# Steps added ahead of waiting TensorE instructions, and a fourth step of lag in the top-k pipeline of a four-layer transformer kernel

## What was changed

The streams get more steps, and they are placed anew. An empty step goes ahead of the transpose of the normalized tile in R; the gate and the key-value projections become two steps; the cross-attention's output matmul, in rounds 2 and 4, becomes a step before that round's scores, with ScalarE's copy of it ahead of the next exponentials. The copies of the conditioning vector and the context (`condB`, `ctxb`) are made at the query projection of the pair before (new helper `set_batch`). In layer 1 the scores start one step earlier, the transposes come four steps behind instead of three, the buffer `e` has five tiles instead of four, and a step follows the MLP's output matmul. The positions of M change.

```diff
@@ -102,7 +102,7 @@
...
 
 LOADS = 2
-LAG = 3
+LAG = 4
 TAIL = LAG + 1
@@ -130,7 +130,7 @@
...
 def scores_at(i):
 
-    return [j for j in ((0, 1) if i == 0 else (i + 1,)) if j < G * TT]
+    return [i + 1] if i + 1 < G * TT else []
 
@@ -141,13 +141,15 @@
...
 def r_uses(l, b):
 
-    yield [("S", ("gate",)), ("S", ("kv",))]
+    yield [("S", ("gate",))]
+    yield [("S", ("kv",))]
     yield from out_proj_uses()
+    yield []
     yield []
...
     yield [("S", ("q",))]
     if l == 1:
-        for i in range(G * TT + TAIL + 1):
+        for i in range(-1, G * TT + TAIL + 1):
             fills = [("S", ("ts", j)) for j in scores_at(i)]
@@ -158,6 +160,8 @@
...
         yield [("S", ("cT", i)) for i in range(2)]
         for r in range(HG + 1):
+            if r in (2, 4):
+                yield []
             yield (([("S", ("co", r // 2 - 1))] if r in (2, 4) else []) +
@@ -173,6 +177,8 @@
...
             yield []
     yield [("S", ("m2",))]
+    if l == 1:
+        yield []
 
@@ -214,10 +220,9 @@
...
     if which == "M":
         if lb[0] != 1:
-            return spread(n, 0.0, 0.42)
-        base = spread(n - 4, 0.0, 0.42)
-        first = n - 4 - 5
-        return sorted(base + [at + 0.012 for at in base[first:first + 4]])
+            return spread(n, 0.02, 0.43)
+        base = spread(n - 5, 0.03, 0.44)
+        return sorted(base + [at + 0.012 for at in base[-5:]])
     if which == "Y":
@@ -349,7 +354,7 @@
...
         pt = sb("pt", [P, 2 * HG * N])
         ptc = sb("ptc", [P, 2 * HG * N])
-        e = sb("e", [P, 4 * HG * LC])
+        e = sb("e", [P, 5 * HG * LC])
         top = sb("top", [P, 2 * HG * 8])
@@ -867,6 +872,7 @@
...
             def norm_T(which, l, b, ready, src):
                 yield
+                yield
                 turn_z((which, l, b, "nT"), l, b, ready, 0, src)
@@ -987,7 +995,6 @@
...
                 yield from out_proj("M", l, b, 1, oec, ("R", l, b, "to" if l == 1 else "co", 1), wcproj[:, :],
                                     by_steps if l == 1 else by_heads, mon, moT)
-                yield
                 yield from norm_T("M", l, b, mz_ready, mon)
@@ -1095,10 +1104,10 @@
...
 
             def rest(l, b):
-                for _ in range(1 + 4 + 3):
+                for _ in range(2 + 4 + 4):
                     yield
                 if l == 1:
-                    for i in range(G * TT + TAIL + 1):
+                    for i in range(-1, G * TT + TAIL + 1):
                         for j in scores_at(i):
@@ -1141,9 +1150,14 @@
...
                     yield
                     for r in range(HG + 1):
+                        if r in (2, 4):
+                            yield
+                        if r == 2 and before(l, b):
+                            act.wait_ge(*is_full("M", *before(l, b), "ot", TT // 2 - 1))
+                        if r in (2, 4):
+                            k = r // 2 - 1
+                            copy(oec[:, k * N:(k + 1) * N], ("R", l, b, "co", k))
                         if r < HG:
-                            if r == 2:
-                                act.wait_ge(*is_full("R", l, b, "co", 0))
                             for p in range(2):
@@ -1151,11 +1165,6 @@
...
                                 act.activation(ptc[0:LC, o_p:o_p + 2 * N], bank_of(*key)[0:LC, :], ACT.Exp,
                                                scale=SCALE, bias=by).then_inc(*emptied(*key))
-                        if r == 2 and before(l, b):
-                            act.wait_ge(*is_full("M", *before(l, b), "ot", TT // 2 - 1))
-                        if r in (2, 4):
-                            k = r // 2 - 1
-                            copy(oec[:, k * N:(k + 1) * N], ("R", l, b, "co", k))
                         yield
@@ -1315,13 +1327,15 @@
...
                 yield
                 yield
+                yield
                 if l == 1:
+                    yield
                     for i in range(G * TT + TAIL + 1):
                         if i < G * TT:
                             pool.wait_ge(top_ready.sem, top_ready.value(l, b, i + 1))
-                            if i >= 4:
-                                pool.wait_ge(*is_full("R", l, b, "tt", i - 4))
-                            e4 = e[:, (i % 4) * HG * LC:(i % 4 + 1) * HG * LC].rearrange("p (h k) -> p h k", h=HG)
+                            if i >= 5:
+                                pool.wait_ge(*is_full("R", l, b, "tt", i - 5))
+                            e4 = e[:, (i % 5) * HG * LC:(i % 5 + 1) * HG * LC].rearrange("p (h k) -> p h k", h=HG)
                             m4 = top[:, (i % 2) * HG * 8:(i % 2 + 1) * HG * 8:8]
@@ -1331,7 +1345,7 @@
...
                         yield
                 else:
-                    for i in range(2 * TT + 1 + HG + 1):
+                    for i in range(2 * TT + 1 + HG + 3):
                         if i == 2 * TT:
@@ -1349,7 +1363,7 @@
...
                 yield
                 yield
-                for _ in range((8 if l == 1 else 2) + 1):
+                for _ in range(10 if l == 1 else 3):
                     yield
@@ -1644,8 +1658,7 @@
...
                     dve.tensor_scalar(src[:, t * P:(t + 1) * P], xtile(b, t), mv_[:, 2 * t:2 * t + 1],
                                       rstd_[:, t:t + 1], ALU.subtract, ALU.mult).then_inc(z_.sem, 1)
-                if which == "M":
-                    yield
+                yield
                 key = (which, l, b, "nT")
@@ -1690,6 +1703,13 @@
...
                 dve.wait_ge(*is_read(*key))
 
+            def set_batch(l, b):
+
+                src = condT if l == 3 else scondT
+                dve.tensor_copy(condB[:, :], src[:, b:b + 1].broadcast_to([P, P]))
+                src = zctxT if l == 0 else ctxT
+                dve.tensor_copy(ctxb[:, :], src[:, b * LC:(b + 1) * LC]).then_inc(batch_set.sem, 1)
+
             def rest(l, b):
@@ -1754,10 +1775,8 @@
...
                        .then_inc(smask_set, 1)
                     dve.wait_ge(smask_set, 1)
-                src = condT if l == 3 else scondT
-                dve.tensor_copy(condB[:, :], src[:, b:b + 1].broadcast_to([P, P]))
-                src = zctxT if l == 0 else ctxT
-                dve.tensor_copy(ctxb[:, :], src[:, b * LC:(b + 1) * LC]).then_inc(batch_set.sem, 1)
+                if (l, b) == SEQ[0]:
+                    set_batch(l, b)
 
@@ -1812,6 +1832,8 @@
...
                 key = ("R", l, b, "q")
                 dve.wait_ge(*is_full(*key))
+                if before(l, b, -1):
+                    set_batch(*before(l, b, -1))
                 if l == 3:
@@ -1828,7 +1850,7 @@
...
                         maxima(bank_of(*key), LC, cmx[:, o:o + 2 * HG]).then_inc(*emptied(*key))
                         yield
-                    for _ in range(1 + HG + 1):
+                    for _ in range(1 + HG + 3):
                         yield
```

More of the change, by code:

```diff
@@ L941, in topk_attention @@
                             for h in range(HG):
-                                o = (j % 4 * HG + h) * LC
+                                o = (j % 5 * HG + h) * LC
                                 mm = pe.transpose(pair[0:LC, h * P:(h + 1) * P], e[:, o:o + LC], ident[:, :])
@@ L1110, in rest @@
                             act.wait_ge(centred.sem, centred.value(l, b, j + 1))
-                            ein = e[:, (j % 4) * HG * LC:(j % 4 + 1) * HG * LC]
+                            ein = e[:, (j % 5) * HG * LC:(j % 5 + 1) * HG * LC]
                             act.activation(ein, ein, ACT.Exp, scale=SCALE).then_inc(exp_ready.sem, 1)
@@ L1739, in top_k @@
                             dve.wait_ge(exp_ready.sem, exp_ready.value(l, b, j + 1))
-                            ej = e[:, (j % 4) * HG * LC:(j % 4 + 1) * HG * LC]
+                            ej = e[:, (j % 5) * HG * LC:(j % 5 + 1) * HG * LC]
                             dve.scalar_tensor_tensor(out=ej, in0=spick[:, (j % 3) * HG * LC:(j % 3 + 1) * HG * LC],
```

## What the kernel has to compute

```python
h = _ln(x) * (1 + sc_msa) + sh_msa
h = _self_attn(h, w_qkv, b_qkv, w_so, b_so)
x = x + h * g_msa
h = _ln(x) * (1 + sc_mca) + sh_mca
h = _topk_cross_attn(h, context, w_q, b_q, w_kv, b_kv, w_co, b_co)
x = x + h * g_mca
h = _ln(x) * (1 + sc_mlp) + sh_mlp
h = _swiglu(h, w_m1, b_m1, w_m2, b_m2)
x = x + h * g_mlp
...
# _topk_cross_attn
scores = jnp.einsum('bqhd,bkhd->bhqk', q, k) / jnp.sqrt(jnp.float32(D)).astype(h.dtype)
top_s, top_i = jax.lax.top_k(scores, TOPK)
attn = jax.nn.softmax(top_s, axis=-1)
vg = jnp.take_along_axis(v_bh[:, :, None, :, :], top_i[..., None], axis=3)
o = jnp.einsum('bhqk,bhqkd->bqhd', attn, vg).reshape(B, L, C)
```

## Where the time went without the edit

| | before |
|---|---|
| time, median of 3 runs | 1863.61 us (1862.02 to 1863.94) |
| time of the profiled execution | 1863.14 us |
| span of the profile | 1861.1 us |
| mean granted TensorE clock | 0.862 |
| TensorE (PE) busy | 1496.5 us, 80% |
| VectorE (DVE) busy | 1206.5 us, 65% |
| ScalarE (ACT) busy | 780.6 us, 42% |
| GpSimd (POOL) busy | 317.5 us, 17% |
| chain that ended last | PE 51%, DVE 28%, ACT 13%, issue 5% |

### Profiler output for the unedited kernel

How to read it: one execution, slowest core, us unless ns; L and a number is a source line. 1 busy time by engine, 2 the same in 40 slices (tenths; PEclk the granted TensorE clock), 3 DMA queues, 4 the chain that set the end, 5 groups by cost and what they waited for, 6 DMA issues and landing times.

```text
span 1861.1 us, 25833 instructions
## 1 busy us (share of the span) xinstructions
PE 1496.5 (80%) x9244; PEld 638.0 (34%) x9278; DVE 1206.5 (65%) x4079; ACT 780.6 (42%) x940; POOL 317.5 (17%) x397
## 2 busy tenths in 40 slices
PE   4877988887877777777778887888889898998976
PEld 3112232333434444343333323333332332323243
DVE  5978766534247788889798777667567665664141
ACT  0053545463224334143454553545444344455513
POOL 2001111112121323212212111021212102101020
PEclk8588889898888788687896997989999898999987
DMA  6102010000000001001002010020100102000000
GB/s 215 51 3 54 18 37 1 3 1 1 10 1 28 1 1 42 11 1 52 3 1 53 33 33 21 1 54 1 54 1 17 38 1 54 1 1 9 6 6 6
DMA packets 23367, 42.93 MB, mean 23 GB/s; under 512 B 5883, under 2 KB 16187, under 8 KB 22856
## 3 DMA queue, kind: packets, MB, share of 16 engines
q1 hardware_dynamic: 22664, 36.17, 7.1%
q10 hardware_dynamic: 576, 5.11, 0.7%
HBM read 30.18 MB, written 11.08 MB: 22 GB/s over the span
## 4 chain that ended last, share of the span: by engine, by line
PE 51%; DVE 28%; ACT 13%; issue 5%; POOL 1%; DMA 1%; SPq 1%; DVEq 0%; ACTq 0%; POOLq 0%
DVE mx L1591 7%; PE ps L837 7%; ACT ptc L1152 5%; PE ps L820 4%; PE ps L1011 4%; PE ps L728 4%; PE ps L998 3%; PE ps L825 3%; PE ps L913 3%; PE ps L924 2%; ACT pt L1084 2%; DVE ps L1588 2%; PE ps L851 2%; PE ps L665 2%; PE ps L678 2%
## 5 line engine op out<-in xcount | busy, mean ns | idle before, releaser
L1084 ACT ACTIVATE pt<-ps 128x1024 f32<-128x1024 f32 x384 | 386.7, 1023 | 433.7 <-PE ps L820 263.4
L1591 DVE TENSOR_REDUCE mx<-ps 128x1 f32<-128x512 f32 x512 | 322.1, 681 | 84.0 <-PE ps L728 82.4
L728 PE MATMUL ps<-kstack,qstack 48*128 48x512 bf16 x768 | 230.2, 442 | 48.3 <-DVE mx L1591 25.1
L1588 DVE CUSTOM_DVE_ANT_0 ps<-ps,smask 128x512 f32<-128x512 f32 x256 | 171.5, 713 | 76.9 <-PE ps L728 76.5
L837 PE MATMUL ps<-pt,vs 128*18 128x512 f32 x1536 | 216.2, 637 | 0.4 <-ACT pt L1084 0.4
L820 PE MATMUL ps<-qstack,kstack 51*128 51x512 bf16 x768 | 170.2, 412 | 43.2 <-ACT pt L1084 14.2
L728 PEld LDWEIGHTS ps<-kstack,qstack 48*128 48x128 bf16 x768 | 52.3, 95 | 266.1 <-issue 127.8
L1613 DVE TENSOR_REDUCE cmx<-ps 128x8 f32<-128x616 f32 x96 | 75.9, 795 | 76.5 <-PE ps L889 38.1
L1661 DVE RECIPROCAL mrden<-ps 128x32 f32<-128x32 f32 x32 | 11.3, 354 | 144.0 <-PE ps L851 144.0
L1689 DVE TENSOR_TENSOR x<-ps,x 128x512 f32<-128x512 f32 x48 | 33.1, 690 | 108.2 <-PE ps L1011 82.4
L924 PE MATMUL ps<-e,kwide 64*77 64x512 f32 x384 | 93.4, 604 | 3.8 <-ACT ptc L1152 2.4
(11 more groups left out here) (244 smaller groups left out, 2426.0 us busy)
## 6 DMA issues: line engine op xcount, KB each, us to landing
qk_parts<-split SPq DMA_DIRECT2D x72, 128.0 KB, 2.4
qstack<-qk_parts SPq DMA_DIRECT2D x48, 96.0 KB
kstack<-qk_parts SPq DMA_DIRECT2D x48, 96.0 KB
qstack<-qk_parts SPq DMA_DIRECT2D x48, 64.0 KB
kstack<-qk_parts SPq DMA_DIRECT2D x48, 64.0 KB
w<-in_w ACTq DMA_DIRECT2D x1, 1856.0 KB, 10.1
w<-in_w ACTq DMA_DIRECT2D x1, 1728.0 KB, 14.0
qstack<-qk_parts SPq DMA_DIRECT2D x48, 32.0 KB
```

The costliest lines, as they stand in the source:

```text
L728: pe.matmul(take(*key)[:, :], qstack[r:r + STACK_Q, j * N + t * P:j * N + (t + 1) * P], kstack[r:r + STACK_Q, j * N:(j + 1) * N], start=Tr ...
L1084: act.activation(pt[:, o_p:o_p + 2 * N], bank_of(*key)[:, :], ACT.Exp, scale=SCALE)\
L1588: dve.tensor_tensor_reduce(bank[:, :], bank[:, :], smask[:, t * N:(t + 1) * N], 1.0, TAKEN, ALU.add, ALU.max, m1).then_inc(*emptied(*key))
L1591: dve.tensor_reduce(m1, bank[:, :], AX_X, ALU.max).then_inc(*emptied(*key))
```

## Timing with the edit

The kernel now needs 3.2% less time.

| | before | changed |
|---|---|---|
| time, median | 1862.82 us (1861.46 to 1863.94, 4 runs) | 1803.45 us (1795.22 to 1813.68, 4 runs) |
| ratio | | 0.9682, 95% interval 0.9644 to 0.972 |
| profiled execution: time, span | 1863.14, 1861.1 us | 1795.22, 1793.3 us |
| TensorE busy, and the rest of the span | 1496.5, 364.6 us | 1481.5, 311.8 us |
| mean granted TensorE clock | 0.862 | 0.878 |

The change took 3.2% off. The profiled execution of the changed kernel is the shortest of its four; they spread over 18 us, with mean granted clocks of 0.878, 0.871, 0.875 and 0.867 at 1795.22, 1804.92, 1801.99 and 1813.68 us. So the two profiles differ by 67.8 us where the medians differ by 59.4 us.

The account below looks back on a forecast made before the run. TensorE, busy 80% of the span, was taken to set most of the end, with VectorE nearly full in layer 1. Savings of 45 us less 17 us given back made 1863.6 - 28 = 1835.6 us, between 1812 and 1864.

Parts of the forecast that it names:

- its term of 15 us: Gate matmuls behind the copies of the conditioning: moving the copies into the batch before saves 15 of 20.6 us.
- The normalization wait: Transposes of the normalized tile behind VectorE: 15 us saved, one step covering about 2 us of a several-us chain.
- The cross-attention's output step: Cross-attention values behind ScalarE's exponentials: 10 of 20.1 us saved, because the next exponentials then compete with the copy.
- The longer lag in layer 1: Top-k transposes behind the selection: 5 of 28.8 us saved, as the wait comes back as one for scores.
- The 17 us that the prediction gave back: Layer 1's later drain in four batches, displaced steps of other streams and growing waits such as row maxima: 17 us lost.

## Afterwards

### Why the prediction was wrong

The forecast was 1836 us, 28 us below the kernel before, with 1812 us as the lowest value of its range. The kernel took 1803.45 us, 59 us less. The direction was right and the size was off by half, and one step of the sum failed outright.

**The largest single cause of the measured gain is one of the smaller edits: the copies of the conditioning vector and of the context, made by VectorE one batch ahead, so that TensorE's gate matmuls at the head of each pipeline body no longer wait for them.** On the kernel before, this edit alone gave 1825.06 us, ratio 0.9787 (0.9766 to 0.9807): 38 of the 59 us. The prediction took 15 us for it, out of a wait of 20.6 us. It is not the whole cause: the changed kernel with only these copies put back had a ratio of 0.9753 (0.9736 to 0.9771), so that all other edits without it gave 46 us. The two gains overlap, 38 and 46 us against 59, and in the traces they are of different kinds. The copies alone took off 8 us of TensorE's idle time and 33 us of its busy time; the other edits without them took off 46 us of idle time and left the busy time as it was (1502.7 and 1504.7 us). The whole change took off 47 us of idle and 21 us of busy time, which is 7 us of idle and 10 us of busy time less than the two parts added up. (Here and below, 6 us are moved from idle to busy time in traces that lack the records of 34 or 35 mask matmuls, the kernel before among them.)

**The step that failed: a wait was priced at its own length or less.** The prediction read each of TensorE's waits as time that comes off the end once, and had no term for the clock. For the copies, its term of 15 us measured 38 us. The profile with the copies alone has only 7.9 us less idle time (358.4 to 350.5), about half of the 15 us of the sum, because other waits grew by the rest of the 20.6 us; and it has 33.4 us less busy time for the same matmuls (1502.7 to 1469.3), for which the sum had nothing. The granted clock explains the second number: its mean was 0.862 before and 0.885 with the copies alone, and in both traces it stood at every moment at one of two levels, 1.2 or 2.4 GHz (0.50 or 1.00). Layer 1 shows how fully it does: TensorE was busy there for 372.36 us at a mean clock of 0.80 before and for 357.53 us at 0.83 with the copies alone, its idle time was the same (117.5 and 117.3 us), and busy time multiplied by clock is the same within the rounding (298 and 297). The waits in question stood at the head of a body, behind a stretch in which TensorE had already stood still several times. At the head of the body that starts layer 3 it waited 1.45, 0.71 and then 1.22 us, the last for the copies; during that last wait the clock fell to 1.2 GHz, and the six gate matmuls then took 1.65 us. Without that wait they took 0.83 us at 2.4 GHz, and the clock fell only 4 us behind their start, at the end of the next wait, for 7 us instead of 10 us. The trace agrees with the Trainium skill, page "TensorE: Matmul & The Clock Gate", Part 1, section "What's actually happening", which says that a hardware block sets the clock by how busy TensorE has been recently. The same page, in "A second HAM failure mode: psum-queue depth-cycling", tells of a kernel in which frequent small idle times between groups of matmuls made the clock oscillate; by that the many waits of one or two microseconds here matter together. The trace agrees, with mean clocks of 0.58 and 0.57 in windows of 20 us at the heads of two bodies before, and 0.91 and 0.83 in the same bodies with the copies alone; over 15 such heads the clock was higher in 11, the same in 2 and lower in 2.

**The normalization wait, which the prediction took to be worth as much as the copies, was worth 15 us, as forecast.** It was the longest on the list, 39.6 us. With the added step alone on the kernel before it fell to 2.4 us, and the median time fell by 15 us (ratio 0.9915, 0.9892 to 0.9937). The prediction's reason was that one step covers about 2 us of a chain of up to 6.1 us; in fact one step covered nearly the whole wait, and most of it came back elsewhere, as the waits for the selected exponentials (28.8 to 34.4 us) and for the row maxima (25.1 to 34.1 us). The two profiled executions differ by 20.0 us of span: only 5.4 us of it is idle time of TensorE (358.4 to 353.0) and 14.6 us its busy time (1502.7 to 1488.1). So the sum's 15 us were right by luck: two errors cancelled. Length on the list of waits did not tell what a wait was worth: 20.6 us gave 38, and 39.6 us gave 15.

**The cross-attention's output step, put down for 10 us, gave nothing that can be measured.** With that edit undone in the changed kernel the ratio to the kernel before was 0.9654 (0.9618 to 0.9691), beside 0.9682 (0.9644 to 0.972) with it. It took 12 us off the wait behind ScalarE's exponentials (20.1 to 8.0 us), and as much was added to the wait for the row maxima on their way through DRAM (10.5 us without the edit, 23.1 us with it).

**The longer lag in layer 1, put down for 5 us, also gave nothing.** With a lag of three in the changed kernel the ratio was 0.9653 (0.9628 to 0.9679). The prediction's reason, that a wait taken off the transposes would come back as a wait for scores, held but for the name: 23.5 us went from the wait for the exponentials, and 11.4 us came back as the window attention's wait for a double bank. Layer 1 took 489.90 us before and 494.50 us with the change. With the copies alone it took 474.80 us, so the other edits together gave back there all that the copies had won; which of them did was not separated. Put back as a group, the lag, the scores' early start, the fifth tile of exponentials, the step behind layer 1's MLP and the positions of the M stream cost 12 us (ratio 0.9745, 0.9723 to 0.9766), of which the prediction had only the 5 us of the lag.

**The split of the gate and key-value projections had no term.** Put back into one step in the changed kernel, the two cost about 12 us (ratio 0.9744, 0.9718 to 0.9771, beside 0.9682, 0.9644 to 0.972), and waits until VectorE had read the key-value bank came back (9.3 and 6.3 us against 1.1 us).

**The 17 us that the prediction gave back were there in layer 1 and were outweighed elsewhere.** They were meant for a longer drain of layer 1 and for waits that grow. From the profiled kernel with the copies alone to the whole change, layer 1 got 19.7 us longer (474.80 to 494.50 us), and the other three layers together got 44.7 us shorter. TensorE's idle time fell by 38.7 us (350.5 to 311.8), while its busy time rose by 12.2 us (1469.3 to 1481.5), as the mean clock went back from 0.885 to 0.878. So on top of the copies all other edits together gave 22 us (1825.06 to 1803.45): their gain is in waits, and the clock took a part of it back. Why the clock was lower there is open; no run took it apart.

### What to carry to other kernels

Before a wait of TensorE is priced, look at the granted clock behind it. A wait that stands among others where TensorE is already thinly fed can cost its length and, on top, the slow matmuls that follow; here 20.6 us of waits were worth 38 us, and most of that was faster matmuls. Move tiny preparations that depend on nothing new, such as broadcasts and copies of constants, to a place long before their use, which clears the head of a pipeline body. And test edits alone on the old kernel as well as undone in the new one: undone, the copies seemed to be worth 13 us, and alone 38 us. Neither number is the share of the edit in the whole, because the gains overlap.

### What the runs showed that I had not expected

- The same set of matmuls, reordered by a few steps, was busy for 1469.3 us at a mean granted clock of 0.885 with the copies alone, and for 1499.2 us at 0.867 in the changed kernel with a lag of three.
- The changed kernel's times spread more from one execution to the next (1795.22 to 1813.68 us in four, with clocks of 0.867 to 0.878) than those of the kernel before (at most 7.2 us within any of the comparisons of seven, with clocks that differed by at most 0.007). The kernel with the output step put back spread in the same way, from 0.865 at 1816.43 us to 0.881 at 1795.64 us.
- The fourth step of lag, without which the wait for the selected exponentials in the changed kernel is 34.5 us instead of 11.0 us, bought nothing.
